# Routed experts on gathered rows instead of dense over all tokens, in a gated cross-attention and MoE kernel on one NeuronCore

## The chip, the core and the metric

The kernel runs on one NeuronCore of a Trainium2 chip. Its engines are PE (TensorE, matmuls), ACT (ScalarE), DVE (VectorE), POOL (GpSimd) and SP (which only issues DMAs). They run their own instruction streams and meet at semaphores. The metric is the device time in microseconds (us) of one launch.

## The reference

Two gated stages on x of 4 x 256 tokens with 256 features. The first is attention with 8 groups (self and cross, fp8-rounded projections); the change leaves it almost alone. The second is a mixture of experts on the normalised result:

```python
scores = sigmoid(xf @ w_router)                       # 1024 tokens, 8 experts
top_vals, top_idx = top_k(scores, 2)
top_vals = top_vals / sum(top_vals)
for e in range(8):                                    # F = 176 hidden columns each
    he = silu(xf @ w1[e]) * (xf @ w3[e])
    out = out + combine[:, e:e+1] * (he @ w2[e])      # combine is 0 for 6 of 8 experts
shared = silu(xf @ ws1) * (xf @ ws3) @ ws2            # FS = 352 hidden columns
x = x + tanh(g_ffn) * (out + shared)
```

## The kernel before, in words

Attention is 32 items (4 batches x 8 groups), `item(i, par)` on every engine, software-pipelined over two items. The expert stage follows. Every matmul operand there is split in a head (fp16) and a tail (bf16) and multiplied three times (`split3`, L278 is the matmul helper): head by head, head by tail, tail by head.

The 8 x 176 routed columns and the 352 shared ones are laid side by side as 1760 hidden columns, that is FT = 14 tiles of 128. Tokens are taken in two halves h of 512. For each of the 28 pairs (h, tile) PE does `up` (12 matmuls of 512 columns), `spread` (one matmul that spreads the combine weight of each token over the tile's hidden columns, with `sel_sb` and `combT`) and `down` (12 matmuls of 256 columns, summed in banks 6 and 7 over all 14 tiles). ACT does `silu_out` (L836) and the head of the hidden values (L626). DVE does two products in `hidden` (L1240 and L1243) and the tail (L1249). So all experts are computed for all tokens.

The FFN weights come through the four slots of `ring` from SP's queue, 768 columns a tile; ACT's `weight_heads` (L626) writes `whi` and DVE's `weight_tails` (L1139, for the last tile L1135 and L1136) writes `wlo`. `moe_early` puts the first four tiles under the last two attention items (30 and 31). `moe_input` (L1126) normalises tokens into `stage`, `input_transposes` (L467) transposes them (four blocks of 128 tokens, then the other four later). The routing (`best`, `route_first`, `route_second`, L1201 to L1227) is a chain of small DVE operations, each of which waits for the one before through `step`. `sums_out` (L1262) adds a half to `x_sb`, and SP stores it (L270).

What sets the order is the text: each engine's list is written out by hand, and a wait at the head of a list holds all that is queued behind it.

Of the kernel before, what the change touches and what calls it, by code (L numbers as in the profile page):

```python
# [17 lines left out]
F32 = mybir.dt.float32  # L18
F16 = mybir.dt.float16
BF16 = mybir.dt.bfloat16  # L20
U16 = mybir.dt.uint16
ALU = mybir.AluOpType
# [22 lines left out]
FT = (E * F + FS + P - 1) // P  # L45
FTAIL = E * F + FS - (FT - 1) * P
UW = 3 * H
EARLY = RING - 1
MID = (B - 1) * S // P
SPLIT_PAIRS = (FT - 1 - EARLY) // 2  # L50

K_INPUT, K_LOGITS, K_ROUTE = 2 * SPLIT_PAIRS, 2 * SPLIT_PAIRS + 1, 2 * SPLIT_PAIRS + 3
ROUTE = 18
# [5 lines left out]
def build(nc, x, ctxT, wall, wp, vecs, scal, wr, ffn, t1, t3, t2, consts, sel, out):  # L59
    with ExitStack() as ctx:  # L60
# [11 lines left out]
        sel_sb = sb("sel_sb", [2 * E + 1, FT * P], F16)  # L72
# [16 lines left out]
        stage = sb("stage", [P, 2048], F32)  # L89
# [30 lines left out]
        lnT = stage[:, :].rearrange("p (c n) -> p c n", c=C)  # L120
# [28 lines left out]
        hmid = xq[:, 3, 0, :].bitcast(F32), xq[:, 3, 1, :].bitcast(F32)  # L149
# [3 lines left out]
        combT = q32[0:2 * E + 1, 640:1152].bitcast(F16)  # L153

        r_s, r_a, r_o1, r_o2, r_s2 = (q32[:, NT * E * n:NT * E * (n + 1)].rearrange("p (n e) -> p n e", n=NT) for n in range(5))
        r_w = q32[:, 448:448 + NT * E].rearrange("p (n e) -> p n e", n=NT)
        r_m = q32[:, 320:352].rearrange("p (m n) -> p m n", m=4)
        comb = q32[:, 352:352 + NT * (E + 1)].bitcast(F16).rearrange("p (n e) -> p n e", n=NT)
# [3 lines left out]
        def bank(n, cols=512, first=0, rows=P):  # L162
            return ps[0:rows, n, first:first + cols]

# [9 lines left out]
            f_zero f_hi f_lo f_bn f_ve f_rs f_x1 f_T f_hiT f_loT f_rt f_sig f_r f_combT_ps f_combT  # L174
            f_h1 f_h3 f_cb f_silu f_t f_h f_hhi f_hlo f_down f_out""".split()
        s = {n: sem(n) for n in names}
        ld_raw = [sem(f"ld_raw{n}") for n in range(RING)]

# [21 lines left out]
        ORDER = list(range(EARLY)) + [FT - 1] + list(range(EARLY, FT - 1))  # L200

        def loaded(j):

            return 16 * (j + 1) if isinstance(j, int) and j < EARLY else 16 * (RING + 2) if isinstance(j, int) and j == FT - 1 else 16 * (j + 4)

        def moe_early(i):

            return (0, 1) if i == ITEMS - 2 else tuple(range(2, EARLY)) + (FT - 1,)

        def split_count(j):  # L210

            return j + 1 if isinstance(j, int) and j < EARLY else RING if isinstance(j, int) and j == FT - 1 else j + 2

        def ring_slot(q):

            return ring[:, :, :].rearrange("p a b -> p (a b)")[:, bass.ds((q % RING) * SLOT, UW)]
# [5 lines left out]
        def _(sp):  # L222
# [4 lines left out]
            for n in range(NW + NP):  # L227
# [19 lines left out]
                if n == 3:  # L247
                    sp.dma_start(cT, ctxT.rearrange("(c p) t -> p c t", p=P)).then_inc(s["ld_ctx"], 16)
                    sp.dma_start(wr_sb[:, :].rearrange("p (c e) -> p c e", c=C), wr.rearrange("(c p) e -> p c e", p=P)).then_inc(s["ld_ctx"], 16)
                    sp.dma_start(sel_sb[:, :], sel).then_inc(s["ld_ctx"], 16)  # L250

            for q, j in enumerate(ORDER):
                if q < RING:
                    sp.wait_ge(s["raw_used_hi"], NP - RING + q + 1)
                    sp.wait_ge(s["raw_used_lo"], NP - RING + q + 1)
                else:
                    sp.wait_ge(s["f_hi"], q - RING + 1)
                    sp.wait_ge(s["f_lo"], q - RING + 1)
                slot = ring[:, q % RING, 0:UW]
                if j < FT - 1:  # L260
                    sp.dma_start(slot, ffn[:, j * UW:(j + 1) * UW]).then_inc(s["ffn_in"], 16)
                else:
                    sp.dma_start(slot[:, 0:H].rearrange("p (c f) -> p c f", c=C)[:, :, 0:FTAIL], t1.rearrange("(c p) f -> p c f", p=P)).then_inc(s["ffn_in"], 16)
                    sp.dma_start(slot[:, H:2 * H].rearrange("p (c f) -> p c f", c=C)[:, :, 0:FTAIL], t3.rearrange("(c p) f -> p c f", p=P)).then_inc(s["ffn_in"], 16)
                    sp.dma_start(slot[0:FTAIL, 2 * H:3 * H], t2).then_inc(s["ffn_in"], 16)

                sp.wait_ge(s["ffn_in"], loaded(j))
            for h in range(2):
                sp.wait_ge(s["f_out"], 2 * h + 2)
                sp.dma_start(out.rearrange("(n p) d -> p n d", p=P)[:, 4 * h:4 * h + 4, :],  # L270
                             x_sb[:, :].rearrange("p (n d) -> p n d", n=NT)[:, 4 * h:4 * h + 4, :]).then_inc(s["st_out"], 16)
            sp.wait_ge(s["st_out"], 32)
# [3 lines left out]
        def _(pe):  # L276
# [185 lines left out]
            def input_transposes(h, banks):  # L462
                pe.wait_ge(s["f_x1"], 4 * h + 4)
                for c in range(C):
                    for n in range(4):
                        k = 4 * h + n
                        last = nc.tensor.transpose(bank(banks[c], P, n * P), stage[:, k * H + c * P:k * H + (c + 1) * P], ident)  # L467
                    last.then_inc(s["f_T"], 1)

            def item(i, par, first=False, project_next=True, transpose_next=True):  # L470
# [20 lines left out]
                if not transpose_next:  # L491
                    input_transposes(0, (0, 1))
# [24 lines left out]
            def logits(h):  # L517

                pe.wait_ge(s["f_loT"], 2 * h + 2)
                for n in range(4 * h, 4 * h + 4):  # L520
# [5 lines left out]
            def up(h, j, par, parts=(0, 1)):  # L526

                k = h * FT + j
# [3 lines left out]
                for p in parts:  # L532
                    for c in range(C):
                        wc = bass.ds(jc + p * H + c * P, P)
# [3 lines left out]
            def spread(h, j, par):  # L538

                tok = slice(512 * h, 512 * h + 512)  # L540
                mm(bank(4 + par), sel_sb[:, bass.ds(j * P, P)], combT[:, tok], True, True).then_inc(s["f_cb"], 1)

            def down(h, j, par, first=False, final=False):

                k = h * FT + j
                if first:
                    pe.wait_ge(*((s["f_out"], 2) if h else (s["acc_done"], ITEMS)))
                wait(pe, "f_hlo", k + 1)
                wc = bass.ds(j * UW + 2 * H, H)
                for t in range(4):  # L550
# [3 lines left out]
                    mm(o, hh, whi[:, wc], first and t % 2 == 0, False, skip_group_check=True)  # L554
                    mm(o, hh, wlo[:, wc], False, False, skip_group_check=True)
                    last = mm(o, hl, whi[:, wc], False, final, skip_group_check=True)
                last.then_inc(s["f_down"], 1)

            def routing_transposes(h, bk):

                pe.wait_ge(s["f_r"], ROUTE * (h + 1))
                cps = ps[0:2 * E + 1, bk, :].bitcast(F16)
                for n in range(4):
                    last = nc.tensor.transpose(cps[:, n * P:(n + 1) * P], comb[:, 4 * h + n, 0:2 * E + 1], ident16[:, :])
                last.then_inc(s["f_combT_ps"], 1)


            logits(0)
            pe.wait_ge(s["f_lo"], split_count(1))
# [3 lines left out]
            routing_transposes(0, 7)  # L573
            pe.wait_ge(s["f_combT"], 1)

            def pair(h, j):

                for u in range(2):
                    if h == 0:
                        wait(pe, "f_lo", split_count(2 * j + u))  # L580
                    up(h, 2 * j + u, u)
                    spread(h, 2 * j + u, u)

                    k = 2 * j + u
                    if h == 0 and isinstance(k, int):
                        if k in (K_INPUT, K_LOGITS):
                            pe.wait_ge(s["f_h"], k)
                        if k == K_INPUT:
                            input_transposes(1, (3, 5))
                        if k == K_LOGITS:  # L590
                            logits(1)
                    down(h, k - 2, u, first=isinstance(k, int) and k == 2)
                    if h == 0 and isinstance(k, int):
                        if k == K_INPUT:
                            pe.wait_ge(s["f_loT"], 4)
                        if k == K_LOGITS:
                            pe.wait_ge(s["f_sig"], 2)
                        if k == K_ROUTE:
                            pe.wait_ge(s["f_h"], k)
                            routing_transposes(1, 4)  # L600

            for h in range(2):
                if h == 0:
                    spread(0, 0, 0)
                    pe.wait_ge(s["acc_done"], ITEMS)
                    spread(0, 1, 1)
                else:
                    for u in range(2):
                        up(1, u, u)
# [5 lines left out]
                with pe.Fori(2, static) as j:  # L615
                    pair(h, j)
# [788 lines left out]
```

## Time and profile before

| | us |
|---|---|
| median of 3 runs | 591.34 (589.56 to 591.37) |
| the profiled execution, its own time | 590.99 |
| its span | 589.2 |
| around the span | 1.8 |
| expert stage, from the first steady `up` to the last `down` | 466.3 to 584.4 |

The page gives busy time per engine over the span, then 40 slices of it, the chain of work that ended last, the costliest groups of instructions, and DMA issues. Matmuls overlap in the pipeline, so the mean duration of one is longer than the distance between two: the rate is the number of matmuls in a stretch, or the length of a piece of the chain over its count.

### The profile page before, as it was taken

The page shows a single profiled execution, that of the slowest core. Times are in us where ns is not written, and L with a number is a line of the kernel's source. Part 1 is how long each engine was busy: PE and PEld are TensorE (multiplying, and loading weights), DVE is VectorE, ACT ScalarE, POOL GpSimd, SP SyncE. Part 2 cuts the span into 40 slices and gives each one's busy share as a digit, 9 for nine tenths or more (in the row PEclk, how much of TensorE's full clock was granted, in tenths as well). Part 3 has the DMA queues.
Part 4 walks back from the last instruction along what each step waited for, and adds up shares of the span by engine and source line. Part 5 has one row for each costly group of instructions (what it writes and reads, how often), then busy time and mean ns, then how long its engine had stood idle before and what let it go on. Part 6 is the DMA issues. An engine that isn't in the chain of part 4 may idle for free.

```text
span 589.2 us, 12726 instructions
## 1 busy us (share of the span) xinstructions
PE 538.5 (91%) x4500; PEld 412.4 (70%) x4500; DVE 459.5 (78%) x956; ACT 379.1 (64%) x1009; POOL 248.6 (42%) x300
## 2 busy tenths in 40 slices
PE   3978548999999999999999999999977999999996
PEld 3857536778888888888888888888855455555554
DVE  5967787788898888888888888888887786665543
ACT  1538766778778778878878878878856554532231
POOL 1111037556766756766766766766762000000000
PEclk9989787999999999999999999999988999999999
DMA  7635833000000000000000000000012030001001
GB/s 252 210 88 148 244 128 90 28 22 2 1 2 1 2 2 2 2 2 2 2 2 2 1 2 2 1 2 2 2 46 63 27 108 27 1 2 37 0 0 36
DMA packets 10412, 23.44 MB, mean 40 GB/s; under 512 B 2049, under 2 KB 4577, under 8 KB 10354
## 3 DMA queue, kind: packets, MB, share of 16 engines
q1 hardware_dynamic: 10354, 22.69, 12.8%
q8 instruction: 34, 0.56, 0.4%
q14 instruction: 24, 0.20, 0.1%
HBM read 19.54 MB, written 1.05 MB: 35 GB/s over the span
## 4 chain that ended last, share of the span: by engine, by line
PE 80%; DVE 9%; ACT 3%; SPq 2%; issue 2%; DMA 2%; POOL 2%; DVEq 0%; ACTq 0%
PE ps L278 66%; PE ps L379 6%; PE ps L430 4%; PE ps L436 2%; DMA ring<-in_wall 2%; DVE wlo L930 1%; POOL rstd L1303 1%; SPq L246 1%; SPq L245 1%; DVE bn L883 1%; DVE plo L1144 1%; POOL late L1324 1%; ACT late L626 1%; DVE negmax L1039 1%; DVE var L1006 0%
## 5 line engine op out<-in xcount | busy, mean ns | idle before, releaser
L1318 POOL TENSOR_SCALAR late<-late,rinv 128x256 f32<-128x256 f32 x128 | 69.7, 557 | 85.2 <-DVE rinv L1047 85.2
L278 PE MATMUL ps<-whi,xq 128*128 128x128 f16 (+1 forms) x512 | 92.2, 247 | 1.8 <-DVE wlo L930 1.1
L278 PE MATMUL ps<-wlo,xq 128*128 128x128 bf16 (+1 forms) x512 | 89.0, 247 | 0.0
L1309 POOL TENSOR_TENSOR qklo<-q,late 128x512 bf16<-128x512 f32 x64 | 74.2, 1159 | 21.0 <-DVE late L1027 21.0
L723 ACT ACTIVATE late<-ps,negmax 128x256 f32<-128x256 f32 x128 | 59.6, 470 | 34.0 <-DVE negmax L1039 34.0
L626 ACT ACTIVATE q<-ps,aff 128x512 f32<-128x512 f32 (+2 forms) x98 | 71.4, 729 | 9.2 <-PE ps L379 5.0
L1303 POOL TENSOR_TENSOR rstd<-var,mhalf 128x10 f32<-128x10 f32 x32 | 64.2, 2006 | 27.5 <-DVE var L1010 27.5
L278 PE MATMUL ps<-late,vuse 128*128 128x256 f32 x256 | 71.9, 410 | 0.2 <-ACT late L626 0.2
L278 PE MATMUL ps<-xq,whi 128*128 128x512 f16 x224 | 66.6, 379 | 0.9 <-DVE late L1243 0.7
L379 PE MATMUL ps<-cst,xn 128*128 128x128 f32 x320 | 53.5, 284 | 11.0 <-DVE xn L1018 5.1
L278 PE MATMUL ps<-phi,catq 128*128 128x256 f16 x256 | 57.6, 273 | 1.7 <-DVE catq L1081 1.7
L278 PEld LDWEIGHTS ps<-late,vuse 128*128 128x128 f32 x256 | 46.9, 202 | 16.1 <-ACT late L626 11.3
L278 PE MATMUL ps<-plo,catq 128*128 128x256 bf16 x256 | 57.6, 273 | 0.0
L278 PEld LDWEIGHTS ps<-whi,xq 128*128 128x128 f16 x512 | 50.4, 98 | 6.1 <-issue 1.7
L278 PEld LDWEIGHTS ps<-wlo,xq 128*128 128x128 f16 x512 | 50.4, 98 | 3.8
L1006 DVE TENSOR_REDUCE var<-sq 128x10 f32<-128x1280 f32 x32 | 47.5, 1485 | 6.7 <-ACT sq L700 6.6
L626 ACT ACTIVATE late<-late 128x512 f16<-128x512 f32 x28 | 17.6, 630 | 53.2 <-PE ps L278 43.9
L626 ACT ACTIVATE late<-ps,sm 128x256 bf16<-128x256 f32 x64 | 26.9, 471 | 35.1 <-PE ps L278 35.1
L278 PE MATMUL ps<-cst,ring 128*128 128x128 f32 x256 | 34.7, 301 | 15.2 <-DMA ring<-in_wall 15.2
L626 ACT ACTIVATE late<-ps 128x512 f32<-128x512 f32 (+1 forms) x72 | 43.3, 603 | 7.4 <-PE ps L278 6.7
L1039 DVE TENSOR_REDUCE negmax<-ps 128x2 f32<-128x512 f32 x64 | 43.4, 680 | 2.5 <-PE ps L278 2.5
L278 PEld LDWEIGHTS ps<-cst,ring 128*128 128x128 f32 x256 | 34.1, 216 | 16.0 <-issue 9.3
(161 smaller groups left out, 1351.0 us busy)
## 6 DMA issues: line engine op xcount, KB each, us to landing
ring<-in_wall SPq DMA_DIRECT2D x16, 512.0 KB, 4.2
ring<-in_ffn SPq DMA_DIRECT2D x13, 384.0 KB, 3.2
ring<-in_wp SPq DMA_DIRECT2D x8, 512.0 KB, 4.3
x_sb<-in_x SPq DMA_DIRECT2D x1, 1024.0 KB, 6.1
vxhi<-phi SPq DMA_DIRECT2D x8, 128.0 KB, 2.3
vxlo<-plo SPq DMA_DIRECT2D x8, 128.0 KB, 2.4
out<-x_sb SPq DMA_DIRECT2D x2, 512.0 KB, 2.9
ring<-in_t SPq DMA_DIRECT2D x3, 96.0 KB, 2.1
```

Of the source, the lines that this page charges most:

```text
L245: sp.dma_start(vxhi[to, b * G * D:(b + 1) * G * D], vshi[rows, b // 2, :]).then_inc(s["ld_vx"], 16)
L278: return nc.tensor.matmul(o, lhsT, rhs, start=start, stop=stop, **k)
L379: last = nc.tensor.transpose(bank(bk, P, h * S + t * P), xn[:, par, blk * D:(blk + 1) * D], ident)
L430: last = nc.tensor.transpose(bank(3 + h, P, tc * S + t * P), prob[:, (2 * h + t) * S + tc * P:(2 * h + t) * S + (tc + 1) * P], ident)
L436: last = nc.tensor.transpose(bank(6, P, h * P), probx[:, 2 * h * SC:(2 * h + 2) * SC], ident)
L626: return nc.scalar.activation(o, i, ACT.Identity, **k)
L723: last = nc.scalar.activation(prob[:, n * S:(n + 1) * S], bank(3 + h, S, (n % 2) * S), ACT.Exp, bias=negmax[:, n:n + 1], accum_out=rsum[:, ...
L1006: V.tensor_reduce(var[:, :], flat_sq[:, :].rearrange("p (g d) -> p g d", d=D), AX, ALU.add).then_inc(s["red_done"], 1)
L1039: V.tensor_reduce(negmax[:, 2 * h:2 * h + 2], bank(3 + h).rearrange("p (t s) -> p t s", t=2), AX, ALU.max, negate=True).then_inc(s["max_do ...
L1303: PL.tensor_tensor(rstd[:, :], var[:, :], mhalf[:, :], ALU.pow).then_inc(s["pow_done"], 1)
L1309: PL.tensor_tensor(qklo[:, cols], q32[:, cols], qk[:, cols], ALU.subtract).then_inc(s["qlo_done"], 1)
L1318: last = PL.tensor_scalar(prob[:, cols], prob[:, cols], rinv[:, n:n + 1], 1.0, ALU.mult, ALU.mult)
```

## The change

The expert weights are packed in another order (3 tiles of the shared expert, then per expert 704 up columns and 512 down columns), 12032 columns in 12 chunks of 1024; POOL makes the tails of chunks 2, 3 and 5. The shared expert is computed as before over 2 x 3 tiles, without `spread`. For the routed experts:

- DVE ranks each token within its two experts (`ranks` are small matmuls with a triangular matrix; `positions` turns them into row numbers), and `block_map` finds for each of 23 blocks of 128 rows its expert, its first row and the rows that are in use. 23 is the most that 2048 pairs in 8 groups can need.
- SP fills a table `rows` in device memory (8192 x 258, 8.45 MB) once during attention. POOL scatters the 8 x 128 normalised tokens into it twice (`send_rows`, 16 indirect DMAs).
- PE reads the 23 weight offsets from `weight_at` into registers, then runs the blocks. Per block b: POOL gathers 128 rows (`fetch_rows`), PE transposes them, ACT and DVE split them, PE multiplies by the expert's up columns (6 matmuls of 352 columns), ACT and DVE make silu and product, PE transposes, ACT and DVE split, PE multiplies down (6 of 256), ACT copies out (`block_out`), POOL scatters the result into `sums` (`send_sums`).
- Then SP loads `sums` in four parts, DVE adds them with their gates (`expert_sums`, 16 operations of 256 columns), and SP stores four parts.

PE's loop is, per b: `block_up(b)`, `hidden_transposes(b-1)`, `block_down(b-2)`, `block_transposes(b+2)`. Gathered rows and results have four buffers each.

```diff
+BLOCKS = 23
+ROOM = B * S
+ROW = H + 2
+GPSIMD_TAILS = (2, 3, 5)
...
+            sp.dma_start(rows_hbm.rearrange("(p n) d -> p n d", p=P), cst[:, 0:ROW].unsqueeze(1).to_broadcast([P, E * ROOM // P, ROW])).then_inc(s["rows_set"], 16)
...
+            for n in range(4):
+                sp.wait_ge(st_y[n], 16 * len(range(n, BLOCKS, 4)))
+            sp.wait_ge(s["f_hi"], CHUNKS)
+            tails_done(sp, CHUNKS - 1)
...
+                sp.dma_start(y_in[n], y_rows[:, 2 * n:2 * n + 2, :]).then_inc(ld_y[n], 16)
...
+            down(0, 0, 0)
+            up(0, 2, 0)
+            down(0, 1, 1)
+            ranks(1, MID, NT)
+            down(0, 2, 0)
+            up(1, 0, 1)
+            up(1, 1, 0)
+            pe.wait_ge(s["f_sum"], 2)
+            down(1, 0, 1)
+            up(1, 2, 1)
+            down(1, 1, 0)
+            down(1, 2, 1)
+            pe.wait_ge(s["f_map"], 2)
+            at_reg = [pe.value_load(weight_at[0:1, b:b + 1], min_val=EBASE, max_val=EBASE + (E - 1) * EW) for b in range(BLOCKS)]
+            pe.wait_ge(s["f_hi"], CHUNKS)
+            tails_done(pe, CHUNKS - 1)
+            pe.wait_ge(s["blocks_set"], 1)
+            pe.wait_ge(s["f_sum"], 4)
...
+            def block_transposes(b):
+
+                pe.wait_ge(ld_row[b % 4], 16 * (b // 4 + 1))
...
+            for b in range(BLOCKS + 2):
+                if b < BLOCKS:
+                    block_up(b)
+                if 1 <= b <= BLOCKS:
+                    hidden_transposes(b - 1)
+                if b >= 2:
+                    block_down(b - 2)
+                if b + 2 < BLOCKS:
+                    block_transposes(b + 2)
...
+            for b in range(BLOCKS + 2):
+                if b < BLOCKS:
+                    block_silu(b)
+                if 1 <= b <= BLOCKS:
+                    block_hidden_heads(b - 1)
+                if b >= 2:
+                    block_out(b - 2)
+                if b + 2 < BLOCKS:
+                    block_heads(b + 2)
...
+            for q in range(4, CHUNKS):
+                if q not in GPSIMD_TAILS:
+                    weight_tails(q)
+                if q == 6:
+                    sums_out(0)
+                    hidden(3, 1)
+                    hidden_tails(3, 1)
+                    hidden(4, 0)
+                    hidden_tails(4, 0)
+                if q == 8:
+                    hidden(5, 1)
+                    hidden_tails(5, 1)
+            sums_out(1)
...
+            def fetch_rows(b):
+
+                if b >= 4:
+                    pool.wait_ge(s["g_xT"], b - 3)
+                    pool.wait_ge(s["g_to"], b - 3)
...
+            def send_sums(b):
+
+                pool.wait_ge(s["g_to"], b + 1)
+                pool.wait_ge(s["g_y"], b + 1)
...
+            pool.wait_ge(s["f_pos"], 1)
+            pool.wait_ge(s["rows_set"], 16)
+            send_rows(0, MID)
+            pool.wait_ge(s["f_pos"], 2)
+            send_rows(MID, NT)
+            pool.wait_ge(s["f_map"], 1)
+            pool.wait_ge(s["blocks_set"], 1)
+            pool.wait_ge(s["rows_out"], 16 * 2 * NT)
+            for b in range(4):
+                fetch_rows(b)
+            for b in range(BLOCKS):
+                if b + 4 < BLOCKS:
+                    fetch_rows(b + 4)
+                send_sums(b)
```

POOL, from the last attention item to the end: what stood there before. `late` is the probabilities of an item, `rs` the inverse deviations.

```order
L1318 TENSOR_SCALAR late<-late,rinv 128x256 x4
L1324 TENSOR_TENSOR late<-late,rinv 128x256
L1362 TENSOR_TENSOR rs<-ve,mhalf 128x2
L60 UNCONDITIONAL_BRANCH
```

And now. `phi` holds the blocks' buffers, `xn` the row numbers; the pair of a gather and a scatter goes on, 19 gathers after the first four.

```order
L1495 TENSOR_SCALAR late<-late,rinv 128x256 x4
L1501 TENSOR_TENSOR late<-late,rinv 128x256
L1539 TENSOR_TENSOR wlo<-ring,whi 128x1024 x2
L1566 TENSOR_TENSOR rs<-ve,mhalf 128x2
L1568 MEMSET phi 128x3944
L1539 TENSOR_TENSOR wlo<-ring,whi 128x1024
L1545 DMA rows<-stage,xn 8192x258 x16
L1552 DMA phi<-rows,xn 128x258 x5
L1559 DMA sums<-phi,xn 2048x256
L1552 DMA phi<-rows,xn 128x258
L1559 DMA sums<-phi,xn 2048x256
```

POOL had nothing to do in the expert stage; it now issues 16 + 23 + 23 indirect DMAs there, and the gather of block b+5 stands behind the scatter of block b.

DVE from the end of the block map to the first block, in the program after (before, this place held three operations of 512 columns per tile). `late` is the shared expert's hidden values.

```order
L1346 SCALAR_TENSOR_TENSOR xn<-xn 128x23
L1359 TENSOR_TENSOR late<-late 128x512
L1231 TENSOR_TENSOR wlo<-ring,whi 128x1024 x2
L1411 SCALAR_TENSOR_TENSOR x_sb<-ps,gate,x_sb 128x512 x2
L1354 TENSOR_TENSOR late<-ps,xq 128x512
L1359 TENSOR_TENSOR late<-late 128x512
L1354 TENSOR_TENSOR late<-ps,xq 128x512
L1359 TENSOR_TENSOR late<-late 128x512
L1231 TENSOR_TENSOR wlo<-ring,whi 128x1024 x2
```

The chunks' tails and the shared expert's last tiles now share one list behind the block map; the last hidden tile, three more tails and the second `sums_out` follow before the blocks.

PE in one round of the block loop, after: the transposes of `hb` (L673) and of gathered rows (L656), the up product of a block and half of a down product.

```order
L329 MATMUL ps<-wlo,phi 128x352
L329 MATMUL ps<-whi,phi 128x352
L673 MATMUL ps<-cst,phi 128x128 x2
L329 ISA
L329 MATMUL ps<-whi,phi 128x256
L329 REGISTER_ALU
L329 MATMUL ps<-wlo,phi 128x256
L329 MATMUL ps<-whi,phi 128x256
```

Before, the same place had 12 matmuls of 512 columns, one of `sel_sb` and 12 of 256 per tile:

```order
L278 MATMUL ps<-xq,wlo 128x512
L278 ISA
L278 MATMUL ps<-q,sel_sb 128x512
L278 ISA
L278 MATMUL ps<-whi,late 128x256
L278 REGISTER_ALU
L278 MATMUL ps<-wlo,late 128x256
```

PE streams fewer columns per token, and now needs DVE, ACT, POOL and device memory between its pieces.

## Rows read from the trace of the kernel before

**Rows 1.** The page: span, busy time of the engines, and their 40 slices.

```profile
span 589.2 us, 12726 instructions
...
PE 538.5 (91%) x4500; PEld 412.4 (70%) x4500; DVE 459.5 (78%) x956; ACT 379.1 (64%) x1009; POOL 248.6 (42%) x300
```

**Rows 2.** The chain of waits: start us, us, what.

```profile
448.69 0.87 DVE wlo L1139
449.55 0.47 DVE wlo L1135
450.02 0.33 DVE wlo L1136
...
451.63 1.48 PE ps L467 x8
...
466.25 37.66 PE ps L278 x213
...
520.82 60.65 PE ps L278 x350
...
585.17 0.66 DVEq L60
```

**Rows 3.** Groups of instructions from 458 to 589 us: busy us, mean ns.

```profile
L1249 DVE TENSOR_TENSOR late<-late 128x512 bf16<-128x512 f32 x28 | 19.4, 691 | 18.1 <-ACT late L626 17.9
...
L1139 DVE TENSOR_TENSOR wlo<-ring,whi 128x768 bf16<-128x768 f32 x2 | 1.9, 959 | 0.1
...
L1202 DVE TENSOR_TENSOR q<-q 128x32 f32<-128x32 f32 x4 | 0.8, 188 | 0.1
...
L1063 DVE SCALAR_TENSOR_TENSOR x_sb<-ps,pscale,x_sb 128x512 f32<-128x512 f32 x1 | 0.7, 744 | 0.0
L1126 DVE TENSOR_SCALAR stage<-x_sb,mv,rs 128x256 f32<-128x256 f32 x2 | 0.7, 408 | 0.0
```

**Rows 4.** Timeline around the last attention item: start us, us.

```profile
451.19 0.44 PE L436 MATMUL ps<-cst,late 128*128 128x128 f32 x2 [2.22 <-POOL late L1324]
...
451.73 0.38 ACT L626 ACTIVATE pxThi<-ps 128x256 f16<-128x256 f32 x1 [2.01 <-PE ps L436]
```

**Rows 5.** POOL's groups over the whole span.

```profile
L1309 POOL TENSOR_TENSOR qklo<-q,late 128x512 bf16<-128x512 f32 x64 | 74.2, 1159 | 21.0 <-DVE late L1027 21.0
L1318 POOL TENSOR_SCALAR late<-late,rinv 128x256 f32<-128x256 f32 x128 | 69.7, 557 | 85.2 <-DVE rinv L1047 85.2
L1303 POOL TENSOR_TENSOR rstd<-var,mhalf 128x10 f32<-128x10 f32 x32 | 64.2, 2006 | 27.5 <-DVE var L1010 27.5
```

**Rows 6.** DMA issues: KB each, median us from issue to landing.

```profile
ring<-in_ffn SPq DMA_DIRECT2D x13, 384.0 KB, 3.2
...
vxhi<-phi SPq DMA_DIRECT2D x8, 128.0 KB, 2.3
...
out<-x_sb SPq DMA_DIRECT2D x2, 512.0 KB, 2.9
```

**Rows 7.** SP's last store in the timeline: start us, us in SP's queue.

```profile
585.86 0.40 SPq L270 DMA_DIRECT2D out<-x_sb  x1
```

**Rows 8.** Windows of 5 us: length, busy PE, PEld, DVE, ACT, POOL, granted clock, DMA.

```profile
30.00:35.00 5.00, 1.89 (x18) 1.70 (x17) 4.97 (x7) 2.40 (x5) 1.64 (x1) 1.00 0.67 197
35.00:40.00 5.00, 5.00 (x21) 2.67 (x20) 3.10 (x6) 1.21 (x1) 0.00 (x0) 0.66 0.03 13
...
50.00:55.00 5.00, 2.62 (x23) 2.38 (x23) 5.00 (x7) 3.80 (x5) 1.57 (x1) 1.00 0.50 112
55.00:60.00 5.00, 4.21 (x37) 3.86 (x35) 4.48 (x12) 5.00 (x7) 0.00 (x0) 1.00 0.92 203
...
80.00:85.00 5.00, 1.39 (x7) 1.40 (x8) 3.10 (x4) 0.67 (x3) 1.96 (x1) 0.81 0.47 156
85.00:90.00 5.00, 2.60 (x13) 1.80 (x12) 4.10 (x7) 4.61 (x6) 3.86 (x3) 0.50 0.00 0
```

More of the change, by code:

```diff
@@ L152, in build @@
         hlo = [pT[:, 512 + 256 * u:768 + 256 * u].bitcast(BF16) for u in range(2)]
[L153 to L158, printed above, removed]
+        xrow = stage[:, :].rearrange("p (n d) -> p n d", n=NT)
@@ new lines, in build @@
+        chosen = small(NT * E // 2, F16).rearrange("p (n e) -> p n e", n=NT)
+        chosen_sum = small(E // 2, F16)
+        gates = small(2 * NT).rearrange("p (k n) -> p k n", k=2)
+        steps = [small(2 * E) for _ in range(4)]
+        starts = small(E)
+        bounds = small(3 * E).rearrange("p (m e) -> p m e", m=3)
+        owner, owner_end = (small(BLOCKS * E).rearrange("p (b e) -> p b e", b=BLOCKS) for _ in range(2))
+        owned = small(3 * BLOCKS * E).rearrange("p (m b e) -> p m b e", m=3, b=BLOCKS)
@@ L515, in _, with logits @@
             cross_values(ITEMS - 1)
-            def logits(h):
-                pe.wait_ge(s["f_loT"], 2 * h + 2)
-                for n in range(4 * h, 4 * h + 4):
+            def logits(part, first, end):
+                pe.wait_ge(s["f_loT"], part + 1)
+                if part:
+                    pe.wait_ge(s["f_pos"], part)
+                for n in range(first, end):
                     for c in range(C):
@@ L572, in _ @@
             up(0, 1, 1)
[L573 to L600, printed above, removed]
@@ L619, in _ @@
-            for u in range(2):
-                down(1, FT - 2 + u, u, final=True)
+            input_transposes(MID, NT, 5)
+            ranks(0, 0, MID)
+            logits(1, MID, NT)
+            pe.wait_ge(s["acc_done"], ITEMS)
+            down(0, 0, 0)
[8 more added lines that the diff above has]
+            up(1, 2, 1)
@@ new lines, in _ @@
+            down(1, 1, 0)
[8 more added lines that the diff above has]
+                pe.wait_ge(ld_row[b % 4], 16 * (b // 4 + 1))
+                wait(pe, "g_xlo", b - 1)
+                for c in range(C):
+                    last = nc.tensor.transpose(bank(b % 2, P, c * P), xg[b % 4][:, c * P:(c + 1) * P], ident)
+                last.then_inc(s["g_xT"], 1)
@@ L1232, in _ @@
+            for n in range(3):
+                V.memset(steps[n][:, 0:E], 0.0)
+            V.tensor_copy(bounds[:, 2, :], offset)
+            route_first(0, early)
             accumulate(ITEMS - 1)
@@ L1393 @@
-    sel = _np.stack([(expert == (r % E if r < 2 * E else E)) for r in range(2 * E + 1)]).astype(_np.float16)
+    n = E * F
+    w1, w3 = w1.reshape(C, P, n + FS), w3.reshape(C, P, n + FS)
+    shared = [_np.zeros((P, ST * P - FS), w1.dtype)]
+    tiles = []
+    for w in (w1, w3):
+        tiles.append([_np.concatenate([w[c][:, n:]] + shared, axis=1).reshape(P, ST, P) for c in range(C)])
+    down = _np.concatenate([w2[n:], _np.zeros((ST * P - FS, H), w2.dtype)]).reshape(ST, P, H)
+    parts = [v for j in range(ST) for v in (tiles[0][0][:, j], tiles[0][1][:, j], tiles[1][0][:, j], tiles[1][1][:, j], down[j])]
```

596 lines of the change are left out of this document (361 added, 235 removed).

## Prediction

> **What bounds the kernel now.** The page first [rows 1]: PE is busy for 91% of the span, POOL for 42%. The chain of waits, read from its end [rows 2], shows where: from 466.25 us on it is PE's matmuls alone, with one break for the routing of the second half, and its longest piece is 350 matmuls in 60.65 us. A tile has 25 matmuls, so that is 14 tiles at 4.33 us. The expert stage is bound by PE's columns. ACT and DVE stay beside it: DVE's third operation of a tile waits for ACT in most tiles [rows 3], and nobody waits for DVE. POOL does nothing after 466 us. So fewer columns on PE can pay, as long as what replaces them is not longer. I therefore lay the new stage out in time, in three stretches, and compare its end with 589.2.
>
> **Stretch 1, up to the first block.** Attention ends a little earlier: the tails of tile 2 and of the last tile leave DVE's list on the chain, 0.87 + 0.47 + 0.33 = 1.7 us [rows 2], and two tails of 1024 instead of 768 columns add 2 x 0.3 (0.96 for 768 gives 1.26 for 1024) [rows 3]. The transposes that began at 451.6 [rows 2] begin at 450.5. There are 12 instead of 8, at 1.48/8 = 0.185 us, 2.2 us; ACT's three copies follow before one semaphore, 1.8 us. DVE starts its list at about 454.5.
>
> That list, not PE, sets the start of the blocks. Its sum: 12 operations of 512 columns for six hidden tiles at 0.69, 8.3 us; seven chunk tails (the last of 768), 8.5; about 60 small operations for routing, ranks and the block map at 0.19 plus 0.02 of hand-over, with seven wider ones among them, 14; four input tails at 0.69, 2.8; the last item's rounding, 2.0; its accumulation and statistics, 2.1; two tokens' normalisation at 0.41, 0.8; four `sums_out` at 0.744, 3.0 [rows 3]. Together 41.5 us. To this come waits where it needs others: for the sigmoid, the output projection, and for ACT's head before each of six tails. I take 8 us, bounded by 4 and 14. So DVE releases PE at 504. PE itself has only 6 x 25-odd matmuls there, some 25 us, and is idle for much of 454 to 500: the shared expert does not fill the time, it waits for routing on DVE, above all `down(0, 2)` behind the block map.
>
> PE then reads 23 weight offsets into registers. It starts after the last down product, near 499.7. No row shows such a load. From below, an instruction handed over takes 0.02 us and all 23 are hidden; from above I take 0.66 us each, DVE's last sequencer step in the chain [rows 2]. I take 0.40, what a store occupies in SP's queue [rows 7], as the nearest thing a sequencer does with memory: 9.2 us, so the blocks start at S = 509 (504 to 515). The Trainium skill (DMA: Bandwidth & Descriptors, Latency and other measured facts) puts a floor of about 600 ns on a `tensor_load`; an estimate from that page is 13.8 us and S = 513.5, and no row here shows it.
>
> POOL scatters 16 times between 471 and the start. With X the time of one indirect DMA on POOL and L from its issue's end to landing, the first rows are in at 471 + 16X + L + X + L. X has no row. From below I take 0.5, a small POOL operation (0.557); from above 2.0, the dearest small one (2.006) [rows 5]. I take 1.2, POOL's 1159 ns for two operands of 512 columns, since descriptors for 128 rows are a loop over data, not a small operation. L from below is 1.9: 2.3 for 128 KB on SP's queue [rows 6] less the 0.40 of its issue [rows 7]; from above 3.2, a transfer of 384 KB [rows 6]. I take 2.1. Then the rows are there at 495.6, before S; at the upper ends they are there at 513.4, about S.
>
> **Stretch 2, the blocks.** PE's work per block is 6 x 352 + 6 x 256 columns and four transposes. A 512-column matmul is 0.216 us apart in a stretch, so 3648 columns are 1.54 us, the transposes 0.74: 2.3 us. ACT has four operations of 176 to 256 columns at 0.38 [rows 4], 1.6; DVE three of that size and two tiny ones, 1.6; POOL 2X. By busy time the 23 blocks cost PE 53 us against 28 x 4.33 = 121 us less the shared 25. That is the gain the change aims at.
>
> But a chain goes round the loop. POOL's list is gather(b+4), scatter(b), gather(b+5), scatter(b+1). Gather(b+5) can't start before `block_out(b)`, which is in round b+2. `block_transposes(b+5)` stands on PE at the end of round b+3, and everything of round b+4 is queued behind it, `block_down(b+2)` too. So from out(b) to out(b+2): scatter X, gather X, landing L, transposes 0.44 [rows 4], six of 352 (0.9), two transposes (0.37), down (0.8 with its drain), ACT's copy 0.38 [rows 4], and hand-overs of 0.2. The cycle is C = 2X + L + 3.1 us for two blocks. The four buffers of rows don't help, since the order of POOL's list is what holds the gather. With the values taken, C = 2.4 + 2.1 + 3.1 = 7.6 us, 3.8 a block; its bounds are 6.0 and 10.3. PE's own rate would be 4.6 for two.
>
> The sum from S: out(0) at +7 (transposes, split, up, silu, product, transposes, split, down, each once, and two rounds of the loop around them); nine cycles to out(18), 68.4; four blocks at PE's rate with the last drain, 7.1, since no gather is left; the last scatter and its landing, 3.3. That is S + 85.8 = 594.8.
>
> The Trainium skill (DMA: Bandwidth & Descriptors, Anatomy of one DMA) gives about 2.0 us plus bytes/436e3 for one DMA issued by GpSimd; 132 KB would be 2.3 us in all, close to SP's 2.3 [rows 6]. With that for a whole gather, C would be 6.6 and the sum 9 us less.
>
> **Stretch 3, the end.** SP loads `sums` only when all scatters have landed. First part 2.6 us, between 2.3 for 128 KB and 3.2 for 384 KB [rows 6]; 16 additions of 256 columns at 0.41 [rows 3], 6.5 us, chained by semaphores; the last store 2.6, hand-overs 0.2: 11.9 us, where PE has nothing to do. Before, this was 4.8 us from the last `down`.
>
> End: 594.8 + 11.9 = 606.7, plus the 1.8 us that lies around the span, 608.5 against the profiled 590.99 (median 591.34). Lower end: S = 504, C = 6.0, last send 2.4 give 588. Upper end: S = 515, C = 10.3, last send 5.2 give 641.
>
> **What costs nothing.** The table's fill of 8.45 MB stands in SP's queue behind the last projection chunk and ahead of the first FFN chunk, which is read 400 us later. POOL's chunk tails (about 2.3 us each, twice 1.159) end by 471; if they ran late they would delay the scatters, which have 13 us to S. The chunk loads (512 KB) come under DVE's list.
>
> **Rivals.** (1) *Gathers are hidden*, faster: if 2X + L is under 1.5, PE's rate holds, C = 4.6, and with S = 504 the end is 575.6. It decides at C = 6.1 with S = 504, or 5.5 with S = 509. For it: PE's busy time falls by over 40 us. Against it: even a plain 128 KB transfer takes 2.3 [rows 6], so 2X + L under 3.0 needs POOL to issue at half a microsecond. 0.19 for any faster end. (2) *PE's clock falls in the blocks*, slower still: PE would be busy for about 60%. In windows with 1.89 and 1.39 of 5 us busy the clock was then 0.66 and 0.50 of full; after 2.62 it stayed at 1.00 [rows 8]. At half speed PE's 2.2 us of columns in C double: nine times 2.2, 628. [...] 0.10. (3) *POOL is dear*: X = 2.0 and L = 3.2, 641. 0.10. (4) *It cancels*: 589.6 to 593.1, 0.05.
>
> **How the numbers follow.** The forecast's mechanism with its middle values has 0.56 and 608.5. With rivals 2 and 3, slower holds 0.76. A difference under 0.3% (1.8 us) can't be told from none. The range is 586 to 640: it takes in the bounds of S, X and L, half clock, and the edge of the faster side, and leaves out rival 1 at PE's rate.
>
> **What would show it.** Right: DVE busy through 455 to 504 with PE idle under the block map; a gap on PE before the first block from register loads; in the blocks PE waiting on DMA into `phi` once every two blocks, out(b) to out(b+2) near 7.6 us; 11 to 12 us without PE at the end. Wrong: blocks 2.3 us apart with PE busy (rival 1); clock 0.5 in the block windows (rival 2); POOL's gathers and scatters back to back with ACT waiting for them (rival 3); DVE's list ending much before 500.

## The result, and the profile after

The changed kernel takes 632.15 us (630.85 to 632.87, 4 runs) against 591.36; the ratio is 1.0696, with a 95% interval of 1.0667 to 1.0724. It is slower, as forecast, but by 41 us and not by 17: the range of 586 to 640 held the time, and the forecast slowdown was less than half of the measured one.

The page of the kernel after, first its span and busy times:

```profile
span 629.0 us, 12650 instructions
...
PE 506.5 (81%) x4312; PEld 405.2 (64%) x4317; DVE 460.4 (73%) x1038; ACT 383.8 (61%) x1052; POOL 320.9 (51%) x364
```

PE's busy time fell by 32 us against [rows 1], while the span grew by 40: columns were saved, and waits took their place. The windows of the expert stage (length, busy PE, PEld, DVE, ACT, POOL, granted clock, DMA share, GB/s) show where:

```profile
465.00:470.00 5.00, 1.46 (x10) 0.97 (x10) 4.58 (x16) 3.34 (x4) 1.35 (x1) 0.50 0.00 0
...
480.00:485.00 5.00, 0.00 (x0) 0.00 (x0) 4.37 (x20) 0.66 (x2) 3.78 (x5) 0.89 0.28 102
...
515.00:520.00 5.00, 0.00 (x0) 0.00 (x0) 0.00 (x0) 0.00 (x0) 0.00 (x0) 0.50 0.00 0
...
530.00:540.00 10.00, 4.41 (x32) 3.22 (x32) 3.05 (x11) 3.12 (x9) 5.81 (x7) 1.00 0.22 67
...
580.00:590.00 10.00, 6.74 (x33) 4.42 (x31) 2.94 (x10) 2.81 (x8) 3.89 (x5) 0.66 0.15 45
...
620.00:629.00 9.00, 0.00 (x0) 0.00 (x0) 6.26 (x15) 0.00 (x0) 0.00 (x0) 0.50 0.67 240
```

Up to 500 DVE is the busiest engine, and PE stands idle while the routing is worked out. From 515 to 520 no engine works at all. In these windows of the blocks no engine is busy for more than 80%, and the clock changes between its two levels: 1.00 is 2.4 GHz, 0.50 is 1.2 GHz. At the end PE is idle for 9 us and more, while `sums` is loaded, added and stored.

The chain of waits in one cycle of two blocks at full clock (start us, us, what), out(b) to out(b+2), without pieces of up to 0.12 us:

```profile
544.59 0.39 ACT phi L701
545.10 0.53 issue
545.84 1.02 POOL sums L1559
546.86 0.31 issue
547.16 2.82 DMA phi<-rows,xn
550.03 0.44 PE ps L656 x2
550.47 0.89 PE ps L329 x6
551.36 0.22 PE ps L673 x2
551.58 0.67 PE ps L329 x6
552.27 0.39 ACT phi L701
```

This is the chain of the forecast, link for link: copy out, scatter, gather, landing, transposes, up, transposes, down, copy out. It takes 7.68 us from copy to copy. PE's links of a later cycle, at half clock, take about twice as long, and that cycle takes 10.2 us from gather to gather (580.64 to 590.84), 2.0 more for these links and 0.6 for a longer landing:

```profile
584.07 0.69 PE ps L656 x2
584.76 1.76 PE ps L329 x6
586.52 0.43 PE ps L673 x2
586.95 1.29 PE ps L329 x6
```

### The profile page after: what moved, and what is told of

Read it like the earlier page. It is cut to its first block, busy times and chain, and to the rows that moved or that the text cites. A ratio compares the mean times of both kernels' runs of the same rounds, so it can differ in the third digit from the quotient of the medians.

```text
span 629.0 us, 12650 instructions
## 1 busy us (share of the span) xinstructions
PE 506.5 (81%) x4312; PEld 405.2 (64%) x4317; DVE 460.4 (73%) x1038; ACT 383.8 (61%) x1052; POOL 320.9 (51%) x364
## 4 chain that ended last, share of the span: by engine, by line
PE 66%; DVE 13%; DMA 6%; issue 6%; ACT 3%; POOL 3%; SPq 2%; POOLq 0%; DVEq 0%; ACTq 0%
PE ps L329 52%; PE ps L430 6%; DMA phi<-rows,xn 4%; PE ps L481 4%; PE ps L487 2%; DMA ring<-in_wall 2%; POOL sums L1559 1%; PE ps L656 1%; ACT phi L701 1%; DVE stage L1224 1%; DVE x_sb L1452 1%; DVE bn L980 1%; DVE wlo L1027 1%; POOL rstd L1480 1%; SPq L295 1%
## 5 line engine op out<-in xcount | busy, mean ns | idle before, releaser
L329 PE MATMUL ps<-whi,xq 128*128 128x128 f16 (+1 forms) x512 | 93.6, 249 | 1.9 <-DVE wlo L1027 1.1
L329 PE MATMUL ps<-wlo,xq 128*128 128x128 bf16 (+1 forms) x512 | 90.4, 249 | 0.0
L329 PE MATMUL ps<-late,vuse 128*128 128x256 f32 x256 | 70.3, 403 | 0.2 <-ACT late L701 0.2
L701 ACT ACTIVATE phi<-ps 128x256 f16<-128x256 f32 (+2 forms) x71 | 28.1, 402 | 54.2 <-PE ps L656 42.8
L329 PE MATMUL ps<-whi,phi 128*128 x184 | 52.9, 345 | 0.9 <-DVE phi L1388 0.7
L1388 DVE TENSOR_TENSOR phi<-ps,phi 128x256 bf16<-128x256 f32 x23 | 9.7, 424 | 55.1 <-ACT phi L701 55.1
L656 PE MATMUL ps<-cst,phi 128*128 128x128 f32 x46 | 11.9, 356 | 41.2 <-DMA phi<-rows,xn 27.2
```

Of the source, the lines that this page charges most:

```text
L329: return nc.tensor.matmul(o, lhsT, rhs, start=start, stop=stop, **k)
L656: last = nc.tensor.transpose(bank(b % 2, P, c * P), xg[b % 4][:, c * P:(c + 1) * P], ident)
L701: return nc.scalar.activation(o, i, ACT.Identity, **k)
L1388: V.tensor_tensor(xlo[b % 2], bank(b % 2, H), xhi[b % 2], ALU.subtract).then_inc(s["g_xlo"], 1)
```

## The experiments

Each edit below is made to the changed kernel, or on top of the edits named. Every ratio is to the kernel before, measured beside the run at 590.6 to 591.0 us.

Two things differ from execution to execution and have to be kept apart from what an edit does. The attention stage of the changed kernel ends sooner or later by up to 2.7 us (the last item's L1153 on DVE starts at 448.86 us in the profile above and at 449.1 to 451.5 in the others). So the start of the blocks is best counted from there. And the nine cycles from scatter 0 to scatter 18 take 76.9 us in the changed kernel's profile, but 72.5, 75.0 and 73.3 in three kernels below whose block loop was not edited (one register load, clearing late, clearing twice), with another share of them at half clock.

**One register load.**

```diff
-            at_reg = [pe.value_load(weight_at[0:1, b:b + 1], ...) for b in range(BLOCKS)]
+            at_reg = [pe.value_load(weight_at[0:1, 0:1], ...)] * BLOCKS
```

> PE reads one weight offset into a register instead of 23, and all blocks use it (so seven of eight experts' weights are left out; the work is the same). Theory (the 14.0 us that PE stands between its last shared product at 506.6 and the first block at 520.65 are 23 register loads one after the other, 0.61 us each): the gap falls to what DVE's list needs, first transposes at about 510.7, span 629.0 - 10 = 619, time about 622. Rival (the gap is the fill of PE's instruction stream or a wait for the rows): first block stays at 520, time 632.

Measured 619.4 us, ratio to before 1.0507 (1.0464 to 1.0551), so 12.7 us less than the changed kernel. PE's first transposes, in the timeline of the changed kernel and then of this one:

```profile
520.65 0.66 PE L656 MATMUL ps<-cst,phi 128*128 128x128 f32 x2 [14.01 <-issue]
```

```profile
511.71 0.63 PE L656 MATMUL ps<-cst,phi 128*128 128x128 f32 x4 [3.52 <-DVE x_sb L1411]
```

The wait of 14.01 us, with no releaser that the profile could name, is gone, and what is left is a wait for DVE's last `sums_out`. The loads come one after the other: 14.0/23 = 0.61 us each. The idle windows after 510 were this. Counted from the end of attention the first block comes 10.4 us earlier, the 10 us that were expected. Another 4.4 us of this profile lie in the blocks, where neither kernel loads a register: its nine cycles take 72.5 us instead of 76.9, at a granted clock of 0.83 to 1.00 in windows of 10 us, where the changed kernel had 0.66 to 1.00.

**Gathers ahead of scatters.**

```diff
-            for b in range(4):
+            for b in range(6):
                 fetch_rows(b)
             for b in range(BLOCKS):
-                if b + 4 < BLOCKS:
-                    fetch_rows(b + 4)
+                if b + 6 < BLOCKS:
+                    fetch_rows(b + 6)
                 send_sums(b)
```

> Only the order of POOL's list: gather(b+6) ahead of scatter(b), six gathers before the loop. Theory (the chain out(b), scatter, gather(b+5), landing, transposes, down, out(b+2) sets 8.5 us per two blocks): the chain is gone, and POOL's own issue is next, 2 x (1.02 + 0.31) = 2.7 us a block, PE's 2.3 to 2.5 beside it; 18 rounds from 529.3 take 49 instead of 76.9 us, time 604 (600 to 608). Rival (blocks are slow because PE's clock is low, or because gathers compete with scatters in the DMA queues): cycle stays at 7.5 to 8.5 us for two, time over 622.

Measured 601.6 us, ratio 1.0175 (1.0147 to 1.0202): 30.5 us less for the order of one engine's list. POOL's timeline in the blocks (start us, us, and idle before):

```profile
536.84 1.01 POOL L1559 DMA_INDIRECT sums<-phi,xn  x1 [0.30 <-issue]
538.16 1.03 POOL L1552 DMA_INDIRECT phi<-rows,xn  x1 [0.31 <-issue]
539.49 1.02 POOL L1559 DMA_INDIRECT sums<-phi,xn  x1 [0.30 <-issue]
540.82 1.02 POOL L1552 DMA_INDIRECT phi<-rows,xn  x1 [0.31 <-issue]
```

Its DMAs stand back to back, 2.65 us per block: the chain is gone, and POOL's own issue bounds the blocks. In the changed kernel the same engine waited between them:

```profile
589.51 1.02 POOL L1559 DMA_INDIRECT sums<-phi,xn  x1 [4.78 <-PE ps L656]
590.84 1.02 POOL L1552 DMA_INDIRECT phi<-rows,xn  x1 [0.31 <-issue]
592.31 1.02 POOL L1559 DMA_INDIRECT sums<-phi,xn  x1 [0.45 <-issue]
593.64 1.02 POOL L1552 DMA_INDIRECT phi<-rows,xn  x1 [0.31 <-issue]
```

**PE kept busy in its wait.**

```diff
                 if b + 2 < BLOCKS:
+                    if b >= 3 and (b & 1):
+                        for u in range(24):
+                            mm(bank(b & 1, 2 * P, 2 * P), tri_sb[:, 0:P], tri_sb[:, :], True, True, skip_group_check=True)
                     block_transposes(b + 2)
```

> In odd rounds from 3 on PE runs 24 extra matmuls of 256 columns (2.6 us at full clock) on a constant, into columns of PSUM that nobody reads, right before the transposes that wait for a gather. Theory (of the mean cycle of 8.54 us only 7.67 are the chain, the rest is PE at half clock): cycles stay at 7.7, granted clock 1.0 in the blocks, 8 us less, time 624. Rival (the variation is the DMA's landing, 2.1 to 3.4 us): clock 1.0 but cycles as before, 632 or more.

Measured 623.0 us, ratio 1.0547 (1.0524 to 1.0569): 24 useless matmuls in every second round make the kernel 9.2 us faster. From scatter 0 to scatter 18 are nine cycles; they take 76.9 us in the changed kernel (529.29 to 606.17, 8.54 each) and 68.5 here (530.30 to 598.75, 7.61 each). The windows of 20 us, the changed kernel first, then this one:

```profile
560.00:580.00 20.00, 14.47 (x78) 9.93 (x77) 6.78 (x24) 6.37 (x19) 8.86 (x9) 0.77 0.12 37
580.00:600.00 20.00, 13.39 (x72) 9.12 (x69) 6.55 (x22) 6.53 (x19) 8.65 (x10) 0.74 0.13 39
```

```profile
560.00:580.00 20.00, 18.55 (x152) 15.13 (x152) 7.09 (x25) 6.87 (x21) 11.01 (x11) 1.00 0.18 52
580.00:600.00 20.00, 18.51 (x148) 14.35 (x146) 8.14 (x30) 7.78 (x23) 10.45 (x11) 1.00 0.12 35
```

So the second cost is the clock: PE at 1.2 GHz doubles the time of the columns that stand in the chain, as the rows of the slow cycle above show. The landing of the gathers on the chain varies in both kernels alike (2.1 to 3.4 us, and 2.2 to 3.3), so it does not make the difference. The 8.4 us are the clock's price in the profiled execution; in the three kernels whose loop was not edited the cycles took 4.1 to 6.5 us more than here.

**POOL's clearing of the buffers moved behind the scatters.**

```diff
-            pool.wait_ge(s["acc_done"], ITEMS)
-            PL.memset(phi_flat[:, 0:at[0]], 0.0).then_inc(s["blocks_set"], 1)
             weight_tails(5)
...
             send_rows(MID, NT)
+            pool.wait_ge(s["acc_done"], ITEMS)
+            PL.memset(phi_flat[:, 0:at[0]], 0.0).then_inc(s["blocks_set"], 1)
```

> POOL's clearing of the block buffers (3.38 us) moves from 461.5, where it runs together with DVE's normalisation, to behind the 16 scatters. Theory (POOL's instruction holds DVE's: two DVE operations of 256 columns took 3.77 us there instead of 0.8): they take 0.8 again and all that hangs on DVE comes 3 us earlier, time 629. Rival (the 3.77 us have another cause, or another wait takes them): 632.

Measured 627.0 us, ratio 1.0604 (1.0579 to 1.0630), 5.1 less than the changed kernel. DVE's normalisation of two token blocks in the changed kernel and POOL's clearing beside it:

```profile
461.54 3.77 DVE L1224 TENSOR_SCALAR stage<-x_sb,mv,rs 128x256 f32<-128x256 f32 x2 [0.22 <-POOL rs L1566]
...
461.46 3.38 POOL L1568 MEMSET phi<- 128x3944 f32 x1
```

And in this kernel, the normalisation, and another DVE operation beside POOL's chunk tail:

```profile
463.96 0.74 DVE L1224 TENSOR_SCALAR stage<-x_sb,mv,rs 128x256 f32<-128x256 f32 x2 [0.22 <-POOL rs L1566]
...
467.68 2.13 DVE L1319 TENSOR_TENSOR xn<-xn 128x96 f32<-128x96 f32 x1
...
467.58 2.12 POOL L1539 TENSOR_TENSOR wlo<-ring,whi 128x1024 bf16<-128x1024 f32 x1 [3.66 <-ACT whi L701]
```

What takes DVE 0.74 us here took 3.77 beside POOL's clearing. The hold moves with the overlap: here an operation of 96 columns, 0.26 us in the changed kernel, lasts as long as POOL's 2.12.

What the hold costs the kernel shows in the start of the blocks. The end of attention in the changed kernel (its first block is at 520.65), then both in this one:

```profile
448.86 0.42 DVE L1153 TENSOR_TENSOR pxTlo<-ps,pxThi 128x256 bf16<-128x256 f32 x1 [1.06 <-ACT pxThi L701]
```

```profile
451.29 0.42 DVE L1153 TENSOR_TENSOR pxTlo<-ps,pxThi 128x256 bf16<-128x256 f32 x1 [1.06 <-ACT pxThi L701]
...
519.79 1.09 PE L656 MATMUL ps<-cst,phi 128*128 128x128 f32 x4 [13.99 <-issue]
```

From the end of attention to the first block are 71.8 us in the changed kernel and 68.5 here, 3.3 less: the 3.0 us that DVE's pair gets back arrive in full. In the kernels with one load, with gathers ahead and with PE kept busy, whose lists are unchanged up to there, PE's last shared product ends 57.8 us after the end of attention, as in the changed kernel, and 54.5 here. The whole kernel's 5.1 us are more than that; in the profiled executions the nine cycles, which the edit does not touch, take 1.9 us less.

**The clearing done twice**, the test from the other side.

```diff
+            PL.memset(phi_flat[:, 0:at[0]], 0.0).then_inc(s["f_zero"], 1)
+            pool.wait_ge(s["f_zero"], 1)
             PL.memset(phi_flat[:, 0:at[0]], 0.0).then_inc(s["blocks_set"], 1)
```

> The changed kernel with POOL's clearing of the block buffers done twice in a row at its place (a useless repeat). Theory (while the clearing runs, DVE's operations of one SBUF operand wait for it): DVE's normalisation of two token blocks, 3.77 us there, is held by the second one too, up to 3.4 us more, time 635.5; if DVE gets its turn between the two, only one of its two operations is held again and the sum is the same. Rival (the 3.77 us are DVE's own, or POOL has slack there): 632.

Measured 634.6 us, ratio 1.0747 (1.0726 to 1.0769), 2.5 more than the changed kernel.

```profile
462.71 6.92 DVE L1224 TENSOR_SCALAR stage<-x_sb,mv,rs 128x256 f32<-128x256 f32 x2 [0.22 <-POOL rs L1566]
...
462.63 3.38 POOL L1568 MEMSET phi<- 128x3944 f32 x1
466.07 3.41 POOL L1570 MEMSET phi<- 128x3944 f32 x1
```

DVE's pair grows by 3.15 us with the second clearing, and the first block comes 75.0 us after the end of attention instead of 71.8:

```profile
450.04 0.42 DVE L1153 TENSOR_TENSOR pxTlo<-ps,pxThi 128x256 bf16<-128x256 f32 x1 [1.06 <-ACT pxThi L701]
...
525.02 1.09 PE L656 MATMUL ps<-cst,phi 128*128 128x128 f32 x4 [13.93 <-issue]
```

The blocks behind it, which the edit does not touch, vary as before: in the profiled executions the nine cycles take 3.6 us less and the four blocks behind them 2.7 more, so the 2.5 us of the whole kernel are a weaker sign than the start of the blocks. POOL's instruction holds DVE's. The Trainium skill (SBUF — State Buffer, SBUF: two separate sides) says that the two share a pair of ports, and that for DVE instructions that need it one engine holds the pair for a whole instruction while the other blocks; these rows agree. Not every DVE operation is held: in the kernel with the clearing late, DVE's product L1354, with one operand in PSUM, took its usual 0.69 us at 492.32, inside the clearing (492.14 to 495.55).

**Three edits together**: gathers ahead, clearing late, and the loads spread.

```diff
             up(1, 1, 0)
+            pe.wait_ge(s["f_map"], 2)
+            load(4)
             pe.wait_ge(s["f_sum"], 2)
...
             down(1, 1, 0)
+            load(4)
             down(1, 2, 1)
-            pe.wait_ge(s["f_map"], 2)
-            at_reg = [pe.value_load(...) for b in range(BLOCKS)]
...
                     block_up(b)
+                    load(1)
```

> Three edits together, on the full computation: POOL gathers b+6 ahead of the scatter of b; POOL's clearing of the buffers after the 16 scatters; PE's register loads spread (4 before the first down product of the second half, 4 before the last one, then one a round behind the up product). Theory (the three costs are separate and add up): of the gathers-ahead kernel's 601.6 us the wait for the loads goes too, 10 us down to what DVE's list needs as with one load, and 3 us of DVE's list: 588 (585 to 592). Rival (a load a round stands on PE's path in the loop, 0.61 us each): 15 rounds with 0.6 more, 597.

Measured 587.1 us, ratio 0.9939 (0.9921 to 0.9956), 0.6% below the kernel before. The costs add up: counted from the end of attention the first block comes 13.7 us earlier than with the gathers ahead alone, which is the 10.4 of the loads and the 3.3 of the clearing. The loads that are left in the loop cost nothing here: two blocks take 5.31 us, as with the gathers ahead alone. In both kernels POOL's issue bounds the blocks, so this does not show yet what a load costs PE.

**The order of the shared expert on top.**

```diff
             up(0, 1, 1)
+            up(0, 2, 0)
             input_transposes(MID, NT, 5)
...
             down(0, 0, 0)
-            up(0, 2, 0)
-            down(0, 1, 1)
             ranks(1, MID, NT)
+            down(0, 1, 1)
...
-            block_map()
             hidden_tails(2, 0)
+            block_map()
```

> The kernel of three edits, and the order in the shared expert: up of tile 2 of the first half before the second input transposes, ranks of the last two token blocks before the second down product, and DVE's third tail before the block map. Theory (DVE waited 3.8 us for that up product at half clock, and PE waited for the third tail behind 5.5 us of block map, so the first block can start 4 to 6 us earlier): 583. Rival (chunk loads and their splits bound the start, since the slots of chunks 8 to 11 come free by DVE's tails): 588, no change.

Measured 580.3 us, ratio 0.9818 (0.9802 to 0.9835). The first block starts at 503.15 instead of 509.57, of which 0.7 us is an earlier end of attention. Which of the three moves gave the other 5.7 was not taken apart.

**Gathers on SP's queue on top.** The rows of a block are consecutive in the table, so a plain DMA with its first row in a register does. DVE writes the first row numbers of the 23 blocks in one more small operation; the diff leaves that out, and SP's three waits ahead of the gathers.

```diff
+            for b in range(BLOCKS):
+                r = sp.value_load(row_start[0:1, b:b + 1], min_val=0, max_val=E * ROOM - P)
+                if b >= 4:
+                    sp.wait_ge(s["g_xT"], b - 3)
+                    sp.wait_ge(s["g_to"], b - 3)
+                sp.dma_start(xg[b % 4][:, :], rows_hbm[bass.ds(r, P), :]).then_inc(ld_row[b % 4], 16)
...
-            for b in range(6):
-                fetch_rows(b)
             for b in range(BLOCKS):
-                if b + 6 < BLOCKS:
-                    fetch_rows(b + 6)
                 send_sums(b)
```

> The reordered kernel, with the 23 gathers as plain DMAs of 128 consecutive table rows on SP's queue, their first row read into a register there (rows of an expert are consecutive in the table). Theory (with the chain gone POOL's issue bounds the blocks, 2 x (1.02 + 0.30) = 2.65 us): POOL has 1.33 us a block left and PE's 2.3 bounds them, 20 x 0.35 = 7 us less, 576. Rival (SP's own load and issue, and four row buffers with a landing of 2.3 us, keep the distance at 2.6 or more): 583 or above.

Measured 572.6 us, ratio 0.9695 (0.9676 to 0.9715): 3.0% faster than the kernel before. Its blocks:

```profile
520.00:540.00 20.00, 19.97 (x156) 14.94 (x154) 13.80 (x47) 12.69 (x38) 9.12 (x10) 1.00 0.39 109
```

PE is busy throughout at full clock, and scatter 0 to scatter 18 take 37.0 us, 2.05 a block. PE's columns bound the blocks, which is what the change could have had. Scatters 3, 12 and 18:

```profile
517.17 0.98 POOL L1570 DMA_INDIRECT sums<-phi,xn  x1 [1.00 <-ACT phi L719]
...
536.31 0.98 POOL L1570 DMA_INDIRECT sums<-phi,xn  x1 [1.10 <-ACT phi L719]
...
548.23 0.98 POOL L1570 DMA_INDIRECT sums<-phi,xn  x1 [1.00 <-ACT phi L719]
```

From scatter 3 to 12 a block takes 2.13 us, from 12 to 18 only 1.99. The last round that has a register load is the one that feeds scatter 12. So where PE bounds the blocks a load in a round seems to cost up to 0.14 us; that the loads are the cause is read from where the slower rounds end, and no run tested it alone.

**Gathers on SP's queue alone**: loads, clearing and the order of the shared expert are as in the changed kernel.

> The changed kernel with one edit, the 23 gathers as plain DMAs on SP's queue; the register loads and the clearing of the buffers stand as they were. Theory (gathers behind scatters on POOL make the chain; without it PE's 2.1 to 2.3 us bound a block): send 0 to send 18 take 38 to 42 us instead of 76.9, and the end is 8 us under the kernel with gathers ahead (601.6): 594. Rival (part of the gain of the last kernel needs the other edits, since blocks start cold after a wait of 14 us): 600.

Measured 590.8 us, ratio 0.9996 (0.9977 to 1.0015). Scatter 0 and scatter 18:

```profile
532.13 1.00 POOL L1562 DMA_INDIRECT sums<-phi,xn  x1 [36.67 <-ACT phi L711]
...
567.84 0.98 POOL L1562 DMA_INDIRECT sums<-phi,xn  x1 [1.00 <-ACT phi L711]
```

The blocks take 35.7 us from scatter 0 to 18, 1.98 a block, so their speed needs none of the other edits. I had expected 38 to 42 for them and 594 for the whole, and was too high in both, by 2.3 and 3.2 us. There is no register load in this loop, and no slower rounds as above. This kernel still waits 13.9 us for its register loads ahead of the first block and equals the kernel before.

## Why the prediction was right in direction and wrong in size

The order of POOL's list, the chain of the forecast, was right. Four terms of its sum were too small: DVE's list, priced by its own operations alone (9.1 us); the nine cycles, summed at full clock (8.5); the register loads (4.7); and the end (1.4). The steps, forecast against the trace of the profiled execution:

| step | forecast | trace | difference |
|---|---|---|---|
| input transposes of the expert stage begin | 450.5 | 448.35 | -2.1 |
| from there to the end of PE's last shared product | 49.2 | 58.3 | +9.1 |
| register loads until the first block | 9.3 | 14.0 | +4.7 |
| first block to out(0) | 7 | 8.1 | +1.1 |
| nine cycles | 68.4 | 76.9 | +8.5 |
| four blocks without a gather to wait for | 7.1 | 7.0 | -0.1 |
| last scatter and landing | 3.3 | 3.3 | 0 |
| sums loaded, added, stored | 11.9 | 13.3 | +1.4 |
| end of the span | 606.7 | 629.0 | +22.3 |

The rows are rounded one by one. The first is luck on the forecast's side: in the other executions of this stage the transposes begin up to 2.7 us later.

**What bounds before, and the chain.** Right. The order of POOL's list made the chain named in the forecast; its removal gave 30 us. PE's own price of a block was put at 2.3 us; with the waits gone it is 1.98. The cycle at full clock was forecast at 7.6 and is 7.61 with PE kept busy. Its parts were a little off and cancelled, which is luck: POOL's issue is 1.02 and not 1.2, and a gather lands 2.8 after its issue begins and not 3.3, but POOL needs 0.86 from the copy's end to the scatter's start and 0.31 between two DMAs where all hand-overs had 0.2. The estimate from the Trainium skill (DMA: Bandwidth & Descriptors, Anatomy of one DMA) was 2.3 us for the whole gather; the row says 2.8. The sum for the rows at the upper ends is 511.4 and not 513.4; nothing hung on it.

**The register loads: the term was mis-sized.** They took 0.61 us each, near my upper end of 0.66 and not 0.40, and their removal brought the first block 10.4 us earlier. An SP issue was the wrong row to lean on. The Trainium skill's floor for a `tensor_load` (DMA: Bandwidth & Descriptors, Latency and other measured facts), about 600 ns, agrees with the trace, and the estimate from it, 13.8 us, was the better one. Of the loads' time DVE's list hid 3.3 us, where the forecast had 4.3: DVE was done at 509.9, PE at 520.65.

**DVE's list: the step that took the rows at their price failed.** I priced DVE's operations alone, though three of POOL's ran beside them. Three DVE operations were held: 3.77 us instead of 0.74, 1.93 instead of 0.17, 1.80 instead of 0.42, together 6.2 us. That is most of the 9.1 by which this stretch was longer, if all three arrive in full; for the 3.0 of the first the two runs on the clearing show it. The other 2.9 us were not taken apart. The longest wait of the list, 3.8 us out of the 8 that I allowed, was for `up(0, 2)`, whose first half ran at half clock:

```profile
453.90 1.80 DVE L1173 TENSOR_SCALAR late<-late 128x1024 f16<-128x1024 bf16 x1
...
468.87 1.93 DVE L1321 COPY stage<-xn 128x6 f32<-128x6 f32 x1
...
479.24 0.69 DVE L1354 TENSOR_TENSOR late<-ps,xq 128x512 f32<-128x512 f32 x1 [3.77 <-ACT xq L904]
```

That POOL's chunk tails cost nothing was said by looking at POOL's slack, and missed what they do to DVE. Only the clearing was undone by itself; that the other two are the same is read from their times, which end with POOL's instruction or just behind it.

**The clock.** Forecast as a rival with 0.10 and 20 us, and kept out of the sum; it came true for some of the cycles, and with PE kept busy 8.4 of the 8.5 us are gone. I had leaned on the granted clock of [rows 8] and left the clock out of the sum. The first round shows it too: its six up matmuls took 1.94 us and later 0.89, which accounts for the +1.1 ahead of out(0). In the changed kernel the clock is 0.77 and 0.74 in the two windows of 20 us shown above, where PE works in bursts with 2.2 to 3.4 us of nothing between them, and 1.00 in both once 24 matmuls fill every second gap. The Trainium skill (TensorE: Matmul & The Clock Gate, HAM oscillation) tells of a kernel whose short bursts between DMA waits fell to the low clock every time; the trace agrees for some bursts only, as 530 to 540 us had 1.00 throughout.

**The end.** The four loads of `sums` are 512 KB each; my 2.6 us stood between rows of 128 and 384 KB. The first landed after 3.67 us and not 2.6.

**The other rivals.** That gathers are hidden became true only with the lists changed, and its price was too high by a tenth: 35.7 and 37.0 us for 18 blocks against 41.4 from PE's rate. POOL's issues took 0.96 to 1.05 us with few exceptions, the longest 1.96, so the dear POOL of rival 3 did not happen. The fill of the table cost nothing that can be seen: the transposes of the expert stage's input began at 448.35 us, where the forecast had 450.5.

## What to carry to other kernels

When an engine issues both the input and the output transfers of a pipelined loop, read its list as a chain: an input queued behind an output that belongs to an older round undoes the prefetch, as it did here with four buffers of rows. Price a loop by its cycle of waits and not by busy time, and then ask what PE's clock does in the gaps. Where an operation of DVE's runs beside one of POOL's, its price alone is a lower bound. When an edit's gain is read from a time of the whole kernel, look whether it lies where the edit is: here the nine cycles of block loops that no edit touched differed by up to 4.4 us, with another share of them at half clock.

## What the runs showed that was not expected

- A GpSimd MEMSET of 3.38 us held a pair of DVE operations of 256 columns (3.77 us instead of 0.74), and two in a row held it for both (6.92). The start of the blocks moved by the same 3 us.
- Bursts of 24 useless matmuls, one in every second round, made the kernel 9.2 us faster, by keeping PE at 2.4 GHz.
- A register load on PE costs 0.61 us when 22 more stand behind it, nothing that can be seen behind six matmuls of 352 columns where POOL's issue bounds the blocks, and by the look of one trace up to 0.14 us there where PE bounds them.
- An indirect DMA of 128 rows mostly occupies POOL for 0.96 to 1.05 us plus 0.30 to the next; rows that are known to be consecutive can leave POOL for SP's queue, which took a block from 2.65 to 2.05 us (1.98 without loads in the loop).
